# Attention plus routed experts on one core: the key blocks of a half in alternating order, and the turn of the row maxima in two halves

**Profile.** The page is one execution under the profiler, slowest core; times in us unless marked ns, Lnnn a source line. Parts: engine busy times, 40 slices in busy tenths (PEclk is TensorE's granted clock), DMA queues, the critical chain, the costliest instruction groups (busy, mean ns, idle before and its releaser), DMA issues.

```text
span 714.0 us, 18442 instructions
## 1 busy us (share of the span) xinstructions
PE 671.9 (94%) x6037; PEld 389.4 (55%) x6037; DVE 576.9 (81%) x1338; ACT 443.5 (62%) x962; POOL 261.3 (37%) x308
## 2 busy tenths in 40 slices
PE   8699889999999999998999999999999999999995
PEld 3456434444444434445999999974444444444543
DVE  6957789989999898896666666678988989999624
ACT  3354117577676776776666666656767667577470
POOL 2565501315656556561000000015454444444641
PEclk9999999999999999999999999999999999999999
DMA  8498971246385364152322222252524516018034
GB/s 237 120 227 234 208 187 21 39 66 117 74 150 103 82 127 79 50 101 58 94 69 68 68 68 68 69 136 52 88 45 68 81 34 101 18 45 204 23 88 120
DMA packets 64621, 69.36 MB, mean 97 GB/s; under 512 B 9934, under 2 KB 52430, under 8 KB 64490
## 3 DMA queue, kind: packets, MB, share of 16 engines
q1 hardware_dynamic: 60394, 60.07, 38.5%
q0 software_dynamic: 4096, 8.40, 4.8%
q10 hardware_dynamic: 64, 0.02, 0.0%
HBM read 41.11 MB, written 26.67 MB: 95 GB/s over the span
## 4 chain that ended last, share of the span: by engine, by line
PE 26%; DVE 20%; issue 5%; DMA 2%; SPq 1%; ACT 1%; ACTq 0%; DVEq 0%
DVE mx L904 10%; PE bank L1428 8%; PE bank L1446 8%; DVE q_high L896 5%; PE bank L1377 2%; PE bank L1342 2%; DVE xn_all L1039 1%; PE bank L1437 1%; DVE xnT L1010 1%; PE bank L1472 1%; PE bank L1307 1%; PE bank L1487 1%; DMA early<-heads_d 1%; DVE mx L896 1%; ACT q_high L804 1%
## 5 line engine op out<-in xcount | busy, mean ns | idle before, releaser
L779 ACT ACTIVATE probs<-bank 128x512 f32<-128x512 f32 (+2 forms) x640 | 313.1, 555 | 166.2 <-PE bank L1342 160.4
L904 DVE TENSOR_REDUCE mx<-bank 128x2 f32<-128x1024 f32 (+2 forms) x200 | 219.0, 1128 | 31.8 <-PE bank L1315 27.0
L681 POOL TENSOR_SCALAR_AFFINE_SELECT probs<-probs 128x512 f32<-128x512 f32 x128 | 87.6, 685 | 304.4 <-ACT probs L779 303.4
L1342 PE MATMUL bank<-stack 64*128 64x512 f32 (+3 forms) x768 | 190.0, 425 | 8.5 <-ACT probs L779 6.1
L1377 PE MATMUL bank<-probs,vst 128*32 128x256 f32 (+2 forms) x2560 | 189.6, 369 | 1.7 <-POOL probs L681 0.9
L1342 PEld LDWEIGHTS bank<-stack 64*128 64x128 f32 x768 | 87.5, 183 | 131.2 <-ACT probs L779 79.5
L1307 PE MATMUL bank<-stack 64*128 64x512 f32 (+3 forms) x768 | 145.1, 371 | 3.8 <-DVE mx L904 2.2
L896 DVE CUSTOM_DVE_ANT_0 q_high<-bank,later_s 128x384 bf16<-128x384 f32 (+1 forms) x240 | 134.4, 618 | 2.6 <-PE bank L1307 1.9
L1307 PEld LDWEIGHTS bank<-stack 64*128 64x128 f32 x768 | 74.8, 186 | 38.4 <-DVE mx L896 14.5
L1377 PEld LDWEIGHTS bank<-probs,vst 128*32 128x32 f32 x2560 | 51.1, 108 | 80.6 <-issue 58.6
L664 POOL DMA_INDIRECT k_high<-slots_out_d,slot x64 | 61.6, 962 | 55.0 <-ACT probs L779 50.3
(11 more groups left out here) (138 smaller groups left out, 472.6 us busy)
## 6 DMA issues: line engine op xcount, KB each, us to landing
stack<-parts_d SPq DMA_DIRECT2D x96, 128.0 KB
slots_in_d<-const_s SPq DMA_DIRECT2D x4, 1152.0 KB, 9.8
tiles_s<-slots_in_d SPq DMA_DIRECT2D x72, 64.0 KB, 1.8
slots_out_d<-k_high SPq DMA_DIRECT2D x72, 64.0 KB, 1.6
early<-in_w_experts SPq DMA_DIRECT2D x8, 514.0 KB, 5.7
stack<-parts_d SPq DMA_DIRECT2D x64, 64.0 KB
parts_d<-probs SPq DMA_DIRECT2D x8, 512.0 KB, 6.3
heads_d<-xnT SPq DMA_DIRECT2D x124, 18.0 KB
```

The lines of the kernel that those rows point to most:

```text
L681: pool.affine_select(out=t, in_=t, compare_op=ALU.is_ge, fill=0.0, base=0, pattern=[[0, HG], [1, P]], channel_multiplier=-1).then_inc(s["d ...
L779: nc.scalar.activation(to, src, ACT.Exp, scale=SCALE).then_inc(s["probs_made"], 1)
L904: v.tensor_reduce(to, src.rearrange("p g (a k) -> p g a k", k=w), AX_X, ALU.max, negate=True).then_inc(s["scores_read"], 1)
L1342: made = mm(st_of(u, n, i)[:, col:col + HALF - q0], kstk[r][g][:, hp, kb * P:(kb + 1) * P], qstk[r][g][:, hp, c * HALF + q0:(c + 1) * HALF ...
```

**Old kernel.**

| | us |
|---|---|
| median of 3 runs (716.31 to 719.5) | 717.66 |
| the profiled execution | 715.69 |
| its span, first to last instruction | 714.0 |
| PE busy | 671.9 |
| DVE busy | 576.9 |
| ACT busy | 443.5 |
| POOL busy | 261.3 |

**Computes.**

```python
xn = layernorm(x)                                  # x: 4 sequences x 1024 rows x 128
q, k, v = xn @ Wq.T, xn @ Wk.T, xn @ Wv.T          # 16 heads of 8, q and k rotated (rope)
attn = softmax(where(causal, -inf, q k^T / sqrt(8))) v   # per head, 1024 x 1024
ffn  = top-2 of 8 experts: relu(xn w1^T + b1) w2^T + b2, weighted by the router
out  = x + attn @ Wo.T + ffn
```

**Patch.** The key blocks of each half are taken in another order, with steps of many and of few columns alternating: 0, 2, 1, 3 in the first half and 0, 7, 1, 6, 2, 5, 3, 4 in the second. The columns of n = 0 to 11 are then 512, 256, 384, 128 | 512, 128, 512, 256, 512, 384, 512, 512. Masked are n = 0 to 3, 5, 7, 9 and 11. What marked the first and last block of a half by its number now asks for its place (`first_of`, `last_of`, `diagonals`).

`in_two` now also asks that the scores issued in the same place are not of a shared step, so that steps 0, 2, 4, 6, 8, 9 and 10 are divided and step 11, of 512 columns, is one call.

In `STEP_USES` the next unit's item 0 moves up behind the turn in place 7, so that items 1 to 6 stand in places 8 to 10 and place 11 has none. The turn becomes two transposes of 64 rows, one for each half of the array's rows, into two banks; DVE's copy gathers from both, and SP (ACT for one group of unit 0) stores both rows of a group with one transfer, two a unit rather than four.

```diff
-    return [(c, kb, max(0, kb - 4 * c) * P) for c in range(2) for kb in range(4 * c + 4)]
+    order = [[0, 2, 1, 3], [0, 7, 1, 6, 2, 5, 3, 4]]
+    return [(c, kb, max(0, kb - 4 * c) * P) for c in range(2) for kb in order[c]]
...
+        def first_of(n):
+
+            return n == 0 or STEPS[n - 1][0] != STEPS[n][0]
+
+        def last_of(n):
+
+            return n + 1 == NS or first_of(n + 1)
+
+        def diagonals(u, n):
+
+            return u * T + len([1 for c, kb, _ in STEPS[:n + 1] if kb >= 4 * c])
...
-        FIRST = 8
+        FIRST = 7
...
-        STEP_USES = ["ii", "ii", "ii", "i", "ii", "ii", "iis", "t", "ii", "ii", "ii", "i"]
+        STEP_USES = ["ii", "ii", "ii", "i", "ii", "ii", "iis", "ti", "ii", "ii", "ii", ""]
...
-                    for n in range(2):
-                        row = KROWS + n
-                        sp.dma_start(qstk[par][g][row:row + 1, :, :].bitcast(F32).rearrange(
-                            "o h (t q) -> o (h t) q", q=P),
-                            mrow[par % 2][(2 * g + n) * PAIRS * T:(2 * g + n + 1) * PAIRS * T, :]
-                            ).then_inc(mrow_stored[par % 2], 16)
+                    sp.dma_start(qstk[par][g][KROWS:KALL, :, :].bitcast(F32).rearrange("n h (t q) -> n (h t) q", q=P),
+                                 mrow[par % 2][2 * g * PAIRS * T:2 * (g + 1) * PAIRS * T, :]
+                                 ).then_inc(mrow_stored[par % 2], 16)
...
-                src = ms[at % 2][0:2 * HG * T, 0:P]
-                v.tensor_copy(mrow[r % 2][:], src).then_inc(s["scores_read"], 1)
+                src = ms[at % 2][0:2 * HG * T, :].rearrange("p (g q) -> p g q", g=2)[:, :, 0:HALF_P]
+                v.tensor_copy(mrow[r % 2][:].rearrange("p (g q) -> p g q", g=2), src).then_inc(s["scores_read"], 1)
...
-                nc.tensor.transpose(ms[use % 2][:, 0:P], mneg[r % 2][:], ident
-                                    ).then_inc(s["scores_made"], 1)
+                for g in range(2):
+                    half = slice(g * HALF_P, (g + 1) * HALF_P)
+                    last = nc.tensor.transpose(ms[use % 2][:, g * HALF:g * HALF + HALF_P], mneg[r % 2][half, :],
+                                               ident[half, half])
+                last.then_inc(s["scores_made"], 1)
...
-                if kb == 0 and (c or past(u)):
+                if first_of(n) and (c or past(u)):
                     pe.wait_ge(s["heads_copied"], 2 * u + c)
                 pe.wait_ge(s["probs_made"], banks_before(u, n + 1))
                 if kb >= 4 * c:
-                    pe.wait_ge(s["diag_masked"], u * 8 + c * 4 + (kb - 4 * c) + 1)
+                    pe.wait_ge(s["diag_masked"], diagonals(u, n))
...
-                return q0 <= P
+                return q0 <= P and not SHARED[(n + LEAD) % NS]
...
-                              start=kb == 0 and begin == 0, stop=kb == 4 * c + 3)
+                              start=first_of(n) and begin == 0, stop=last_of(n))
```

More of the change, by code:

```diff
@@ L819, in _ @@
             act.wait_ge(s["scores_read"], place_in_order["turn", 0, NI] + 1)
[L820 to L823, removed]
+            act.dma_start(qstk[0][1][KROWS:KALL, :, :].bitcast(F32).rearrange("n h (t q) -> n (h t) q", q=P),
+                          mrow[0][2 * PAIRS * T:4 * PAIRS * T, :]).then_inc(mrow_stored[0], 16)
             unit(0)
@@ L1000, in copy_rows @@
                 if not isinstance(u, int) or u >= 2:
-                    dve.wait_ge(mrow_stored[r % 2], 32 * u if r % 2 == 0 else 32 * (u - 1))
-                src = ms[at % 2][0:2 * HG * T, 0:P]
-                v.tensor_copy(mrow[r % 2][:], src).then_inc(s["scores_read"], 1)
+                    dve.wait_ge(mrow_stored[r % 2], 16 * u if r % 2 == 0 else 16 * (u - 1))
+                src = ms[at % 2][0:2 * HG * T, :].rearrange("p (g q) -> p g q", g=2)[:, :, 0:HALF_P]
+                v.tensor_copy(mrow[r % 2][:].rearrange("p (g q) -> p g q", g=2), src).then_inc(s["scores_read"], 1)
             def heads_out(u, c):
@@ L1374, in products @@
             def products(r, n, begin, end):
-                c, kb, _ = STEPS[n]
+                kb = STEPS[n][1]
                 for h in range(HG):
                     last = mm(pv[32 * h:32 * h + 32, begin:end], vst[r % 2][:, kb, h, :], probs[n % 3][:, h, begin:end],
-                              start=kb == 0 and begin == 0, stop=kb == 4 * c + 3)
+                              start=first_of(n) and begin == 0, stop=last_of(n))
                 return last
@@ L1414, in mrow_count @@
             def mrow_count(u, r):
-                return 32 * (u + 2 - r % 2)
+                return 16 * (u + 2 - r % 2)
             def stack_count(u, r):
```

**Predicted.** It took PE to pace the leg from turn to copy and DVE's reads the rest. Its terms, −1.5 − 0.4 + 0.85 − 1.1 + 0.6 = −1.6 on the profiled 715.69, gave 716.1 us against the median, range 709 to 723.

**Outcome.** The kernel now needs 0.86% less time.

| | before | after |
|---|---|---|
| median of six runs, us | 718.96 (716.31 to 721.25) | 712.47 (709.06 to 714.24) |
| ratio of after to before, 95% interval | | 0.9914 [0.9885, 0.9943] |
| profiled execution, us | 715.69 | 713.98 |
| its span, us | 714.0 | 712.3 |
| its mean granted clock | 0.991 | 0.981 |

The kernel is 0.86% faster. The forecast was 716.1 within 709 to 723, with the largest chance (0.41) on "no change that can be measured". So the time lies inside the range, but past the bound of 0.5%: it is the faster side, which had 0.33, that came.

What follows compares the result with a forecast made beforehand.

Steps and rivals of the forecast that it cites:

- no change that can be measured: Forecast case for the whole kernel: time within 0.5%, 3.6 us, of before; chance 0.41.
- Leg A: From a unit's turn of the maxima to the copy of the finished second half, PE-paced: +0.85 to 9.75 us.
- the ring takes back: Slower rival: full steps in places 8 to 11 wait for banks, 0.63 a unit, 720.5 to 725 us; chance 0.27.
- DVE never waits: Faster rival: halves join without a gap before item 8 and the turn costs PE nothing, 706 to 711 us; chance 0.32.
- leg B: From that copy over items 7 to 19 and the split to the next turn, DVE-paced: shorter by 0.43 plus 0.40 before the experts.
- The ranking steps: Places 7 to 9 of units before the experts: half of their 3.0 us becomes hidden, −1.5 (0 to −3.0).
- The stretch with the experts: Unit 7's longer leg A, +0.85 us, with no leg B to give it back; experts and unit 8, 0.
- Leg B's end in a plain unit: Items 9 to 19 and split before the experts: the last seven reads take 7.98 instead of 8.38 us, −0.40.
- The turn: PE's transposes of the maxima, once a unit in leg A: 0.13 instead of 0.26 us, −0.13.
- Units 9 to 14: Six periods behind the experts at −0.18 us each (leg A +0.41, leg B −0.59): −1.1.
- The first half of unit 15: From the last turn to the first half's copy, 23.75 us before: +0.6, between −0.6 and 1.3.
- per plain unit: 0.0: Period of a plain unit before the experts: +0.85 − 0.43 − 0.40 = 0.0, so 27.6 us.

Runs made afterwards that it cites:

- experiments 9: The changed kernel with DVE's reduction of item 3, in leg A, made twice, the first into an unread tile: 725.36 us.
- experiment 10: The changed kernel with DVE's reduction of item 17, in leg B, made twice, the first into an unread tile: 734.59 us.
- experiment 4: The changed kernel with item 7 written in place 11 ahead of the copy and no item in place 3: ratio 0.9981 to the kernel before.
- 11: The changed kernel with an item in place 11 ahead of the copy and one item each in places 3 and 4: ratio 0.9941 to the kernel before.
- Experiment 3: The changed kernel with the items in their old places, item 6 behind the copy again: ratio 0.9940 to the kernel before.
- experiment 2: The changed kernel with the old turn, one transpose of 128 rows and four transfers: ratio 0.9948 to the kernel before, median 713.25 us.
- experiment 1: The kernel before with only the new turn: two half transposes, one gathering copy, two transfers a unit; ratio 1.0036, median 720.51 us.
- experiment 6: The changed kernel with the new order of key blocks in the first half alone, the second in its old order: ratio 1.0230 to the kernel before.
- experiment 7: The changed kernel with the new order of key blocks in the second half alone, the first in its old order: ratio 1.0122 to the kernel before.
- experiment 12: The changed kernel with items in place 11, one each in places 3 and 4, and sequence 2's output projection moved to place 5: ratio 0.9923.

**Why the prediction came out as it did.**

**What held.** The reading of the kernel as two legs, one of PE and one of DVE, held, and experiments 9 and 10 confirm its second half directly. Leg A was to become 9.75 and is 9.64. The wait between the copy and item 8 was to be 0.6 and is 0.44, and from the copy to item 9 it was to be 3.40 and is 3.31. The last seven reads were to take 8.0 and take 8.04. The call of 512 columns was to take 1.01 and takes 1.00. The full steps in a row do not make the ring of banks wait in a unit with items: the rival "the ring takes back" did not come, and the waits of scores for ACT went. "DVE never waits" did not come either, since the 0.44 is there; and had the gap gone, experiments 4 and 11 show that only about 0.1 of it would have been given back in a unit, because PE is next in line right behind it.

One reading of the prediction was wrong without a cost: before, leg A held six of the cheaper items, not seven (the seventh was read behind the copy, as its own account of leg B says).

**The terms that were mis-sized**, by size:

- *The ranking steps*, −1.5 taken of 0 to −3.0. Measured −3.99 over five units, of which 5 × 0.38 = 1.9 is what a plain unit gains as well (none had been forecast) and 2.1 belongs to the ranking units. The excess over five plain periods falls from 3.0 to 0.9, and that 0.9 is in unit 1 (28.10); units 2 to 5 take 27.20 to 27.33. PE's longer leg A hides the rest. The mechanism was the one named; half was taken where most was due.
- *The stretch with the experts*, +0.85 for unit 7's longer leg A plus 0 for the rest. Measured −1.26. Leg A did grow (8.91 to 9.62). But I had looked only at PE's pieces: before, item 6 stood behind the copy, and the experts' first transpose came 1.76 behind it (331.18 to 332.94). Now it comes 0.80 behind (329.92 to 330.72). Experiment 3 puts the item back, has the transpose 1.69 behind the copy and loses 0.7 here. So from turn 8 to the first transpose it is 10.42 for 10.67. Of the remaining 1.0, unit 8 gives 0.28, from the end of the experts' work to its turn, and 0.73 lies inside the experts' work, 141.22 for 141.95, which I have not taken apart. The item's place is not the cause of this 1.0: behind the first transpose experiment 3 takes 158.85, the changed kernel 158.79.
- *Leg B's end in a plain unit*, −0.40 for the reads. Measured −0.60: the reads gave 0.34, and 0.24 came from the split's first operation, which takes 0.17 where it took 0.41. This is told below; the prediction had no term for it.
- *The turn*, −0.13. Measured −0.18: the next item starts 0.08 behind the turn, where the transpose of 128 rows took 0.26, and experiment 2 gives 0.2 a unit. Of the 0.18, halving the transpose gives 0.06 (0.20 in experiment 1, where products follow as before). The other 0.12 comes with the item behind it instead of products, and is the saving of a further change of mode which the prediction weighed beside its sum.
- *Units 9 to 14*, −0.18 a unit taken, −0.07 measured. Item 9's read is 3.57 behind the copy there, not 3.40, because a combine lies between (545.55, 555.18, 558.75 are turn, copy and read of unit 11), and units 13 and 14, with leg A of 10.55 and 9.95 (9.90 and 9.37 with the items back, experiment 3), gain nothing: 57.13 for 57.04.
- *The first half of unit 15*, +0.6 within −0.6 and 1.3. Measured +1.98, outside these bounds. The mistake is the −0.63 for waits on ACT that were to go: behind the last turn the profile of before shows no wait of PE for ACT, and PE's busy time was the whole 23.75; it is 25.25 now, with 0.5 of waiting besides. The new work of 1.3 came in full and about 0.7 more. It shows in a wait of 0.48 at 674.57 and in scores of two pairs that hold PE for 0.68 and 0.79 where others take 0.42 (before had one of 0.67 too).

**Sum.** The terms without the start come to −1.15 in the prediction and −4.5 in the trace. The start, predicted at −0.4, is +2.8 in this one execution through its clock. Over all runs the medians differ by 6.5 (0.9885 to 0.9943, so 4 to 8 us), which the −4.5 fits. The step at which the forecast failed to be "faster" is that plain units would not gain, "per plain unit: 0.0"; they gain 0.38, since each of the three pieces came out below its place in the sum: leg A by 0.11, copy to item 9 by 0.09 and the end of leg B by 0.20. The range took the time in; the mechanism of the forecast, a leg A that grows by what leg B loses, held only for its first half.

**What stays open.** Why unit 0 and the projections get a lower clock in some executions (unit 0 takes 25.2 to 30.6 us over the fourteen profiles, the shortest at a granted clock of 1.00, two of the longest at 0.80 and 0.83) was not tried, and the ratios carry some of it. Experiment 1's 0.36%, 2.6 us, lies within that spread.

**What to carry to other kernels.**

Cut the period at a point that both engines pass, and price each leg by the engine that sets its pace: PE's busy time fell by 1.2 us a unit and the period by 0.38, 0.24 of it because the split stopped waiting for POOL's mask; and DVE's 2.5 idle us in PE's leg had room for 0.5. Look at what stands just behind the last piece of a stage (the item behind the copy) as well as at what is in it. Waits of PE of about 2 us were each followed by a lower clock, which cost one leg 2.6 us more than its work: after a move that makes DVE late for PE, look at the granted clock behind it too. The halves of one reordering can both be slower alone and faster together (here the first half alone lost much of it to the clock).

**What the runs showed of the hardware.**

- **The price of a product call is that of a change, not of the call.** 16 matmuls of 256 columns in a row and 8 of 512 take the same 1.00 us; 8 of 256 between scores take 0.57. Two half transposes take 0.20 ahead of products and 0.08 ahead of a matmul of 64 rows.
- **A small DVE operation waits for POOL's mask to end.** The split's first operation, two inputs of 128x16, takes 0.17 or 0.18 by itself, also beside POOL's issuing of indirect transfers. Where it starts while the masking operation of 128x512 runs, it ends with it. In the kernel before:

```profile
124.73 0.64 POOL L681 TENSOR_SCALAR_AFFINE_SELECT probs<-probs 128x512 f32<-128x512 f32 x1 [12.09 <-ACT probs L779]
124.88 0.52 DVE L978 TENSOR_TENSOR mx<-mx 128x16 f32<-128x16 f32 x1
...
293.35 0.63 POOL L681 TENSOR_SCALAR_AFFINE_SELECT probs<-probs 128x512 f32<-128x512 f32 x1 [1.41 <-ACT probs L779]
293.60 0.41 DVE L978 TENSOR_TENSOR mx<-mx 128x16 f32<-128x16 f32 x1
...
519.58 0.64 POOL L681 TENSOR_SCALAR_AFFINE_SELECT probs<-probs 128x512 f32<-128x512 f32 x1 [1.44 <-ACT probs L779]
520.07 0.17 DVE L978 TENSOR_TENSOR mx<-mx 128x16 f32<-128x16 f32 x1
```

The pairs end at 125.37 and 125.40, 293.98 and 294.01, 520.22 and 520.24, though the second starts 0.15, 0.25 and 0.49 behind the first. With the second half in its old order (experiment 6) it is 0.41 again (279.68, beside a mask from 279.44); in experiment 7, with the new one, 0.17. That is why this gain of 0.24 a unit came before the experts only. It agrees with the Trainium skill, "SBUF — State Buffer", section SBUF: two separate sides: VectorE and GpSimd share a pair of ports under an exclusive lock, a VectorE operation with two inputs in SBUF needs it against a GpSimd operation that reads SBUF, and the later one blocks.
- **A long single wait of PE can be followed by a lower clock.** Inside the units all five waits of 1.75 us or more (1.84 and 1.83 in experiment 6, 2.04 and 1.75 in 11, 2.02 in 12) were followed by 0.50, for some 4 to 10 us. Waits of 1.0 to 1.4 went either way. In experiment 6 one of 1.03 left the clock at 1.00 in units 11 and 12 and was followed by 0.50 in units 9 and 10; in experiment 4 one of 1.23 left it in unit 10 and was followed by 0.50 in unit 13. One of 1.06 left it (experiment 12, turn of unit 12). Falls with no wait over 1 us ahead of them exist too, as in unit 4 of experiment 10, and I have no cause for them.
